# A state-space block on eight cores: another order of the lead and the queues, and x blocks taken out of PSUM by VectorE

### What is the reference?

```python
h = _layernorm(x) * (1 + ca) + sa                     # sa, ca, ga, sb, cb, gb: silu(c) @ wmod
proj = h @ in_proj_w.T                                # gate | x, B, C | dt
xBC = silu(causal_conv4(proj[x, B, C]) + conv_b)
dt = softplus(proj[dt] + dt_bias);  dA = -exp(A_log) * dt;  cum = cumsum(dA)
scores = (C @ B.T) * tril(exp(cum_i - cum_j)) * dt    # per head
y = scores @ x  +  (C * exp(cum)) @ state.T  +  D * x
state = exp(cum_last) * state + (dt * exp(cum_last - cum) * B).T @ x
g = rmsnorm_per_group(y * silu(gate)) * norm_w
x = x + ga * (g @ out_w.T)                            # 128 heads of 64 in 8 groups, float32
x = x + gb * ffn(_layernorm(x) * (1 + cb) + sb)       # top-2 of 8 LoRA experts on a 512x512 base
```

### Which lines change?

The x blocks of groups 1 to 7 are taken out of PSUM by VectorE (`x_weigh`): the main half is copied, the prefix half is multiplied by `pw` on its way to SBUF. ScalarE's `x_evac` keeps B and the blocks of group 0; GpSimd's `prefix_x` keeps group 0. Waits that stood ahead of a whole list now stand in the operation that reads (`d_ld`, `cdec_ld`, `cum_st`, `cols_done`, `modcol_done`). The loads are issued in another order, and the lists of `lead` and `step` on all engines are ordered anew.

```diff
 # SyncE
-            load_wmod(0)
-            load_wmod(1)
-            load_piece(PIECES[0])
-            for p in PIECES[1:NR]:
-                load_piece(p)
-            load_wmod(2)
-            load_wmod(3)
-            sp.dma_start(nw64[:], nw_in).then_inc(nw_ld, 16)
...
+            def lead():
+                load_wmod(0)
+                load_piece(PRO_PIECES[0])
+                load_wmod(1)
+                load_piece(PRO_PIECES[1])
+                sp.dma_start(nw64[:], nw_in).then_inc(nw_ld, 16)
+                load_wmod(2)
+                load_piece(PRO_PIECES[2])
+                load_piece(PRO_PIECES[3])
+                sp.dma_start(dcol[:], d_in.partition_broadcast(P)).then_inc(d_ld, 16)
+                load_wmod(3)
+                load_piece(PRO_PIECES[4])
...
+                load_piece(PRO_PIECES[8])
+                load_dec(0, 0)
+                load_piece(PRO_PIECES[9])
+                load_piece(PRO_PIECES[10])
+                decay_consts()
+                load_dec(0, 1)
+                load_piece(PRO_PIECES[11])
+                load_wmod(4)
+                load_wmod(5)
 # TensorE, prefix_state
-                pe.wait_ge(px_done, 2 * g + h + 1)
+                if g == 0:
+                    pe.wait_ge(px_done, h + 1)
+                else:
+                    pe.wait_ge(tx_free, last_x(g, h) + 1)
 # TensorE, step (its whole order after the change)
+                if T == 0:
+                    modulation(4)
+                project(s)
+                inter(T, 0)
+                gate(T, 0)
+                x_transposes(s - LAG)
+                intra(T, 0)
+                if m == 0:
+                    prefix_state(g, 1)
+                project(s + 1)
+                scores(T + 1)
+                project(s + 2)
+                x_transposes(s + 1 - LAG)
+                inter(T, 1)
...
+                x_transposes(s + 2 - LAG)
...
+                gate(T, 1)
+                project(s + 3)
...
+                x_transposes(s + 3 - LAG)
+                project(s + 4)
+                out_product(T - 1)
+                x_transposes(s + 4 - LAG)
 # TensorE, lead
-            for n in range(NPRO):
-                project(n)
-                x_transposes(n - LAG)
-                if n == 7:
-                    dt_transposes()
-                if n == 8:
-                    modulation(2)
-                if n == 10:
-                    modulation(3)
-            scores(0)
+            def lead():
+                project(0)
+                project(1)
+                project(2)
+                x_transposes(0)
+                project(3)
+                project(4)
+                project(5)
+                x_transposes(1)
+                x_transposes(2)
+                modulation(2)
...
+                modulation(3)
+                x_transposes(9)
+                scores(0)
 # ScalarE, x_evac
+                if g >= 1 and j != JB:
+                    return
...
-                    h = (j - JX) // (XB // 2)
-                    if g >= 1:
-
-                        act.wait_ge(is_done, ISPOS[("pre", g - 1, h)] + 1)
-                    if g >= 2:
-                        act.wait_ge(xd_done, 2 * (MT * (g - 2) + MT - 1) + h + 1)
-                    o = 0 if g % 2 == 0 else MT
-                    dst = xall[:, o:o + MT + PT, (j - JX) * P:(j - JX + 1) * P]
+                    dst = xall[:, 0:MT + PT, (j - JX) * P:(j - JX + 1) * P]
 # VectorE
+            def x_weigh(n):
+                if block(n) is None or x_block(n) is None:
+                    return
+                g, j = BLOCKS[n]
+                if g == 0 or j == JB:
+                    return
+                h = (j - JX) // (XB // 2)
+                c = slice((j - JX) * P, (j - JX + 1) * P)
+                o, q = (0, 0) if g % 2 == 0 else (MT + PT, PT)
+                dve.wait_ge(tx_done, x_block(n) + 1)
+                if g >= 2:
+                    dve.wait_ge(xd_done, 2 * (MT * (g - 2) + MT - 1) + h + 1)
+                V.tensor_copy(xall[:, o:o + MT, c], xbank[:, q * P:(q + MT) * P].rearrange("p (t n) -> p t n", n=P))
+
+                dve.wait_ge(is_done, ISPOS[("pre", g - 1, h)] + 1)
+                q = MT if g % 2 == 0 else 0
+                a = g * HG + 2 * (j - JX)
+                V.tensor_tensor(xall[:, MT:MT + PT, c].rearrange("p t (h n) -> p t h n", n=HP),
+                                xbank[:, q * P:(q + PT) * P].rearrange("p (t h n) -> p t h n", t=PT, n=HP),
+                                pw[:, :, a:a + 2].unsqueeze(3).to_broadcast([P, PT, 2, HP]), ALU.mult).then_inc(tx_free, 1)
 # VectorE, step: x_weigh(s - LAG) to x_weigh(s + 4 - LAG) stand behind tap(s, 3), tap(s + 1, 3),
 # gT_rest(T - 1, 1), rest_of(4) and mixed_so_far; the lead and the rest are ordered anew
 # GpSimd
-            def prefix_x(g, h):
...
+            def prefix_x(h):
...
             def x_times_D(T, h):
-
+                if T == 0:
+                    pool.wait_ge(d_ld, 16)
+                if T == 1:
+                    pool.wait_ge(modcol_done, 4)
+                pool.wait_ge(tx_free, last_x(T // MT, h) + 1)
...
-                if m == 0:
-                    prefix_x(g, 1)
+                x_times_D(T, 0)
                 x_dt(T, 1)
+                x_times_D(T, 1)
                 rms(T - 1)
-                x_times_D(T, 0)
                 y_sum(T, 0)
+                s_rest(T, 1)
+                gated(T, 0)
+                x_rest(T, 1)
+                x_dt(T + 1, 0)
                 scale_state(T, 0)
-                x_times_D(T, 1)
...
-                if m == 1:
-                    prefix_x(g + 1, 0)
-                x_rest(T, 1)
-                s_rest(T, 1)
-                x_dt(T + 1, 0)
-                gated(T, 0)
-                y_sum(T, 1)
                 scale_state(T, 1)
                 x_rest(T + 1, 0)
+                y_sum(T, 1)
                 s_rest(T + 1, 0)
                 gated(T, 1)
...
             pool.wait_ge(cols_done, 3)
-            pool.wait_ge(d_ld, 16)
-            pool.wait_ge(cdec_ld, 16)
-            prefix_x(0, 0)
-            x_dt(0, 0)
-            x_rest(0, 0)
-            s_rest(0, 0)
+            lead()
```

More of the change, by code:

```diff
@@ L407, in _ @@
[L407 to L418, removed]
@@ L419, in _ @@
-            load_wmod(4)
-            load_wmod(5)
-            for T in range(NT):
[L422 to L451, removed]
@@ new lines, in piece, with last_pieces, end_loads @@
+            def piece(T, i):
+                q = step_pieces(T)
+                if T < NT - 2 and i < len(q):
+                    load_piece(q[i])
+            def last_pieces(T):
+                if T != NT - 2:
+                    return
+                for p in step_pieces(NT - 1):
+                    load_piece(p)
+            def end_loads(T):
+                if T != NT - 2:
+                    return
+                sp.wait_ge(blk_done, gate_pos(NT - 3, 1) + 1)
+                for dst, src in ((f_wb, wb_in), (f_wlr, wlr_in), (f_lb, lb_in), (f_bb, bb_in.partition_broadcast(P))):
+                    sp.dma_start(dst, src).then_inc(fw_ld, 16)
+                sp.wait_ge(xc_done, NBLK)
+                sp.wait_ge(tx_done, x_block(NBLK - 1) + 1)
+                sp.wait_ge(gate_st, 16)
+                for i, dst in enumerate((f_ga, f_gb)):
+                    sp.dma_start(dst, gate_dram[i].partition_broadcast(P)).then_inc(fg_ld, 16)
+                for i in range(MT):
+                    sp.dma_start(f_x[i], x_in[PRE + i * P:PRE + (i + 1) * P, :]).then_inc(fx_ld, 16)
@@ L452, in _, with step @@
+            def step(T):
+                load_dec(T + 1, 0)
+                piece(T, 0)
+                gate_rows(T)
+                piece(T, 1)
+                piece(T, 2)
+                piece(T, 3)
+                end_loads(T)
+                load_dec(T + 1, 1)
+                last_pieces(T)
+                piece(T, 4)
+                piece(T, 5)
+                piece(T, 6)
+            lead()
+            for T in range(NT):
+                step(T)
             for i in range(MT):
@@ L670, in dt_transposes @@
                 r.then_inc(dtT_done, 1)
[L672 to L681 removed]
+            def lead():
[9 more added lines that the diff above has]
+                modulation(2)
+                project(6)
+                x_transposes(3)
+                project(7)
+                x_transposes(4)
+                dt_transposes()
+                x_transposes(5)
+                project(8)
+                x_transposes(6)
+                project(9)
+                x_transposes(7)
+                project(10)
+                project(11)
+                x_transposes(8)
+                modulation(3)
+                x_transposes(9)
+                scores(0)
+            lead()
             pe.wait_ge(cols_done, 3)
@@ L869, in step @@
                     copy_row(4)
+                x_evac(s - LAG)
+                heads_of(0)
+                s_head(T, 1)
```

(215 more changed lines are left out.)

202 lines of the change are left out of this document (94 added, 108 removed).

### Where does the old version spend its time?

The page is one execution under the profiler, slowest core; times in us unless marked ns, Lnnn a source line. Parts: engine busy times, 40 slices in busy tenths (PEclk is TensorE's granted clock), DMA queues, the critical chain, the costliest instruction groups (busy, mean ns, idle before and its releaser), DMA issues.

```text
span 707.6 us, 9846 instructions; the slowest of 8 cores (695.3 to 707.6 us)
## 1 busy us (share of the span) xinstructions
PE 619.0 (87%) x3268; PEld 305.9 (43%) x3268; DVE 607.3 (86%) x795; ACT 489.2 (69%) x908; POOL 403.2 (57%) x311
## 2 busy tenths in 40 slices
PE   3776988999999999999898998979897989788776
PEld 0333432454444554454444544544454445334333
DVE  3378976899898998999889989998999989947946
ACT  1554674767776796878777887878887878756521
POOL 1000049457683949575866587657866786746421
PEclk9888998878888889999999899999999999888989
DMA  8723334542534133533444243424342424046000
GB/s 249 230 88 97 123 90 149 119 149 90 138 120 153 19 106 131 137 123 94 145 120 149 90 149 120 149 90 150 119 150 90 149 90 149 31 148 160 36 0 31
DMA packets 26212, 83.48 MB, mean 118 GB/s; under 512 B 3121, under 2 KB 3761, under 8 KB 26034
## 3 DMA queue, kind: packets, MB, share of 16 engines
q1 hardware_dynamic: 25314, 82.25, 37.2%
q10 hardware_dynamic: 848, 0.60, 0.3%
HBM read 82.18 MB, written 0.66 MB: 117 GB/s over the span
## 4 chain that ended last, share of the span: by engine, by line
DVE 31%; PE 31%; POOL 15%; issue 12%; ACT 7%; DMA 3%; SPq 0%; ACTq 0%; POOLq 0%; DVEq 0%
DVE z L1006 9%; PE bank L468 7%; DVE wo_lo L354 7%; PE bank L470 6%; PE bank L469 6%; POOL s_lo L361 3%; PE bank L635 3%; DVE z L1024 3%; POOL g_sb L1438 2%; DMA raw<-in_w 2%; POOL g_sb L368 2%; DVE wx_lo L354 2%; DVE wg_lo L354 2%; POOL xdt_lo L1418 2%; POOL xall L1426 2%
## 5 line engine op out<-in xcount | busy, mean ns | idle before, releaser
L1006 DVE SCALAR_TENSOR_TENSOR z<-bank,conv_c,z 128x511 f32<-128x511 f32 (+3 forms) x240 | 171.2, 717 | 17.8 <-ACT z L751 13.9
L468 PE MATMUL bank<-hT_hi,wx_hi 128*128 128x512 f16 (+1 forms) x320 | 124.5, 389 | 4.0 <-DVE z L1006 3.5
L469 PE MATMUL bank<-hT_lo,wx_hi 128*128 128x512 f16 (+1 forms) x320 | 124.2, 388 | 0.0
L470 PE MATMUL bank<-hT_hi,wx_lo 128*128 128x512 f16 (+1 forms) x320 | 123.9, 387 | 0.0
L361 POOL TENSOR_TENSOR s_lo<-dec,s_hi 128x1024 f16<-128x1024 f32 x28 | 64.3, 2297 | 65.2 <-ACT s_hi L839 65.2
L1426 POOL TENSOR_TENSOR xall<-xall,pw 128x512 f32<-128x512 f32 x32 | 41.4, 1313 | 95.9 <-DMA cdec<-cdec_dram 75.9
L760 ACT ACTIVATE th<-z 128x512 f32<-128x512 f32 x80 | 48.5, 606 | 52.7 <-DVE z L1006 52.2
L751 ACT ACTIVATE z<-bank,conv_c 128x512 f32<-128x512 f32 x80 | 59.8, 749 | 35.2 <-PE bank L470 34.9
L822 ACT ACTIVATE dec<-dec,cols 128x128 f32<-128x128 f32 x256 | 77.8, 388 | 0.0
L354 DVE SCALAR_TENSOR_TENSOR wo_lo<-raw,nw,wo_hi 128x512 f16<-128x512 f32 x64 | 74.3, 1200 | 0.0
L1418 POOL TENSOR_TENSOR xdt_lo<-xdt,xdt_hi 128x512 f16<-128x512 f32 x32 | 47.0, 1469 | 30.9 <-ACT xdt_hi L847 30.9
(11 more groups left out here) (193 smaller groups left out, 1465.9 us busy)
## 6 DMA issues: line engine op xcount, KB each, us to landing
raw<-in_w SPq DMA_DIRECT2D x104, 512.0 KB, 8.0
dec<-cum_dram SPq DMA_DIRECT2D x32, 512.0 KB, 5.8
wo_hi<-in_wmod SPq DMA_DIRECT2D x6, 512.0 KB, 9.0
wo_lo<-in_wmod SPq DMA_DIRECT2D x6, 512.0 KB, 7.8
xall<-in_x SPq DMA_DIRECT2D x4, 256.0 KB, 4.6
wg_hi<-in_wb SPq DMA_DIRECT2D x1, 1024.0 KB, 8.9
z<-gate_dram SPq DMA_DIRECT2D x2, 256.0 KB, 11.2
th<-in_x SPq DMA_DIRECT2D x2, 256.0 KB, 11.0
```

The lines of the kernel that those rows point to most:

```text
L468: mm(out_ap, ah, bh, start=(k == 0), stop=False)
L469: mm(out_ap, ah, bl, start=False, stop=False)
L470: last = mm(out_ap, al, bh, start=False, stop=(k == n_k - 1))
L1006: V.scalar_tensor_tensor(z[:, n % 3, s:w], proj[pos % NPB][:, 0:w - s], conv_w(g, j, 3 - s), z[:, n % 3, s:w], op0=ALU.mult, op1=ALU.add). ...
```

### How fast was the old version?

| | before |
|---|---|
| median of 3 runs | 711.26 us |
| profiled execution, its own time | 709.27 us |
| its span on the slowest core | 707.6 us |
| spans of the eight cores | 695.3 to 707.6 us |
| TensorE matmul busy | 619.0 us (87%) |
| VectorE busy | 607.3 us (86%) |
| ScalarE busy | 489.2 us (69%) |
| GpSimd busy | 403.2 us (57%) |
| chain that ended last | VectorE 31%, TensorE 31%, GpSimd 15%, issue 12%, ScalarE 7% |

### What happened to the run time?

| | before | after |
|---|---|---|
| median, first sitting (4 and 4 runs) | 711.38 us (705.54 to 728.03) | 689.99 us (687.75 to 690.18) |
| median, a second sitting (7 and 4 runs) | 723.32 us (704.04 to 741.26) | 707.27 us (701.32 to 715.77) |
| median span of the cores at a granted clock of 0.95 to 0.98, all runs | 696.4 us (63 cores) | 684.6 us (42 cores) |
| median span of the cores at a clock of 0.90 to 0.93, all runs | 707.6 us (40 cores) | 699.0 us (13 cores) |

A forecast was written before the change was run, and what follows sets the result against it. VectorE and TensorE were taken to bound the steady part together: VectorE's 431 + 35 - 7 = 459 us, with idle 470, is 15 us more; the lead returns 5 to 8, net about +7, so 718 us, range 696 to 738.

The forecast's parts named there:

- faster: Whole kernel: faster by over 2%, chance 0.2; within 2% had 0.47, slower by over 2% had 0.33.
- VectorE has the least room: Steady part, 150 to 605 us: VectorE busy 431.27 of 455 us, only 23.7 us idle, so the change loads the fullest engine.
- The new operations on VectorE cost 0.41 us each, 37 to 46 us in all: Two 256-column PSUM operations for each of 56 blocks, 112 in all; about 33 to 40 us inside the steady part.
- 5 to 8 us come back because GpSimd stretches VectorE's SBUF work less: VectorE's SBUF operations: with a tenth of GpSimd's work gone, 5 to 8 us of VectorE time return.
- ScalarE and GpSimd have slack, so little of the work taken from them lies on the path: ScalarE loses some 33 us of x copies, GpSimd some 37 us of prefix products; little of that shortens the path.
- 2 to 3% idle are left on VectorE in the steady part: Steady part: VectorE's need of about 459 us plus this idle makes 470 us, 15 us more than before.
- The lead gives back 5 to 8 us: Before the steps: GpSimd stops waiting 75.9 us for decay constants, loads and modulations interleave with projections; some 5 to 8 us.
- The way to the other side: Order takes most of VectorE's idle, freed ScalarE hands over sooner, lead shrinks 15 us; ends near 692 us; no separate chance.

### Why was the prediction wrong?

The prediction said 718 us, 7 us slower, and gave 0.2 to "faster". Measured were 690 us where before took 711; among cores of about the same granted TensorE clock the gain is 9 to 12 us (684.6 against 696.4 us at 0.95 to 0.98, 699.0 against 707.6 us at 0.90 to 0.93).

The main cause of the measured gain of 21.4 us: the new lead starts the steps 7.4 us earlier (the first inter product, medians of the eight cores, 97.8 and 105.2 us), and the lead alone is worth 5.5 to 7.7 us at equal clock. The new steps with the old lead take 2.9 to 6.5 us less, although VectorE, the fullest engine, does 46 us of new work in them. It can, because its other SBUF operations became 29 us shorter (285.8 to 256.6 us in sum) and its idle time fell by 19 us (89.6 to 70.6 us, on cores at clocks of 0.957 and 0.967). The remaining 10 to 13 us go with the clock of that sitting: the change's cores all kept 0.96 or more, and the kernel before had a slowest core at 0.908. In another sitting the change's cores fell to 0.84 to 0.93, too, and its median was 707 us.

Point by point:

- *VectorE has the least room.* Right. With the change it is busy 446.9 of 455 us in the steady part (150 to 605 us), and its share of the chain that ended last is 59%.
- *The new operations on VectorE cost 0.41 us each, 37 to 46 us in all.* Right: 0.411 and 0.408 us, 56 of each, 45.9 us.
- *5 to 8 us come back because GpSimd stretches VectorE's SBUF work less.* This is the step that failed. That GpSimd stretches this work was right, the size was not: 29 us came back. The estimate went by the amount alone, a tenth of GpSimd's work. That is about what came of it when VectorE took over the x blocks and all lists kept the old order: the five large kinds of SBUF operations took 278 to 291 us in sum, and that kernel was 25 to 28 us slower than before at equal clock. What counts is also which operations meet. One wx_lo operation (the low half of a weight) that began 0.07 us behind a GpSimd operation of 2.13 us took 3.15 us, another with GpSimd idle 1.21. In the new order the wo_lo operations take 0.79 us in the mean where they took 1.19 (the shortest take 0.73), while wx_lo got longer, 1.66 us against 1.36. The order with the new lead, but without VectorE taking the x blocks, gave back some 13 us of the 29. With 35.3 us of GpSimd work that nobody waits for put back into the change, VectorE's SBUF operations took 14 us longer and the kernel 9 to 17 us; with GpSimd's old list put back, and nothing else, they took 17 us longer and the kernel was 9 to 11 us slower than before at equal clock.
- *ScalarE and GpSimd have slack, so little of the work taken from them lies on the path.* This missed, too. On core 3 of the kernel before VectorE waited 18.2 us for GpSimd to add up `g_sb` (10.3 of them in the steady part); in the change it waits nothing for it, and this is about as much as its idle time fell. Handing over the x blocks alone left 5.3 us of this wait (on one core), the lead and order alone 8.4, both together none. What the wait was worth by itself was not tried.
- *2 to 3% idle are left on VectorE in the steady part.* Near: 1.8% (8.1 of 455 us). The steps were to become 15 us longer by this sum, and became 2.9 to 6.5 us shorter.
- *The lead gives back 5 to 8 us.* Right in size, 5.5 to 7.7 us, wrong in one reason: GpSimd's first prefix product still stands idle for 75.1 us, now until pw is laid out, so its wait for the decay constants was not what held the lead. On cores at full clock TensorE's waits for the convolution at the lead's transposes fell from 13.8 to 7.7 us, which fits the new places of the transposes; this was not tried alone.
- *The way to the other side: the order takes VectorE's idle time and the lead shrinks by 15 us, 692 us.* Its end was met with the help of the clock, its terms in part: VectorE's idle time fell, the lead shrank by half of that, and it did not name the shorter operations.

The clock was left out of the prediction. At 0.79 to 0.81 of full speed TensorE becomes the bound (busy 49 to 50 of 50 us with the new lead alone), and at a mean clock of 0.83 to 0.87 the cores of the kernel before take 726 us. The Trainium skill ("TensorE: Matmul & The Clock Gate", section "Seeing it yourself") tells of a peak-current limiter that takes a whole die to 13/16 of the clock. The level agrees with the 0.79 to 0.81 of the traces; here it came by pairs of cores: in one execution cores 4 and 5 had a mean clock of 0.849 and cores 6 and 7 of the same die 0.959 and 0.964. What decides which pair falls was not found.

What stays open: whether VectorE's, ScalarE's or GpSimd's list alone would be enough beside the x blocks on VectorE. TensorE's list alone was not (726.0 us at a clock where before takes 701.5), and without GpSimd's list the rest was not (710.8). Open, too, is whether the change itself has a part in its better clock.

### What carries over to other kernels?

When VectorE and GpSimd are both busy, cost an operation with two SBUF inputs by what runs beside it: look at the same operation at its shortest and at its mean, and take the difference, summed over all such operations, as the most that an order of the two lists can give back. Here that was some 75 us on core 3 of the kernel before (wo_lo, the low half of a weight, alone: 64 times 1.194 minus 0.736 us); 29 us of it came back, and they helped to pay for 46 us of new work. A hand-over between engines and the order of their lists belong together: here giving the x blocks to VectorE cost 25 to 28 us by itself, the new order without that cost 11 to 13 us even with the faster lead, and only both together gained. On all eight cores compare spans at the same granted clock, in narrow bands, before comparing medians, as a sitting with a kinder clock looked like 10 us and more of gain.

### What did the runs show of the hardware that was not expected?

The granted TensorE clock falls by pairs of cores (0 and 1, 2 and 3, 4 and 5, 6 and 7) to 0.79 to 0.81, for stretches of 50 us and more. The two cores of a pair stay within 0.023 of each other in every execution listed, while the two pairs of one die lie up to 0.11 apart, and they differ from run to run: the same kernel before had cores from 691 us (mean clock 0.964) to 739.5 us (0.804). GpSimd work that no one waits for is not free: 35.3 us of it on an engine with 50% idle cost 9 to 17 us, as VectorE, idle for only 2% of the steady part, became 14.6 us busier on the same list.
